# Second group's input norm in the first front, SyncE's last store behind the second list's row loads

### Which function is being tuned?

```python
x = x + mamba(layernorm(x), ...)            # inside: layernorm again, in_proj, conv, silu, scan, gate, out_proj, + its input
x = x + cross_attention(layernorm(x), ctx)  # softmax(x ctx^T) ctx
x = x + moe(layernorm(x), ...)
# moe: scores = softmax(x gate_w^T); top 6 of scores + gate_b
#      y[token] += scores[token, e] * (silu(x w1[e]^T) * (x w3[e]^T)) w2[e]^T   for the chosen e
#      + (silu(x ws1^T) * (x ws3^T)) ws2^T
```

### What was edited?

SyncE's `store_out(LAST)` moves from ahead of the weight loads of the loop's first refills to behind the row loads of the two opening experts and of the first three refills. The statistics and the application of the second group's first norm (`first_norm(1)`, `first_apply(1)`) move on VectorE from the first and second step of the first scan into the first front, around the first two channel blocks of the convolution; its roots (`front_root(1)`) move on GpSimd from the first scan to behind those of the first group.

```diff
@@ sync
             for q in range(FIRST, RING):
                 load_expert(q, opening[q - FIRST])
-            store_out(LAST)
...
                 load_rows(q, opening[q - FIRST])
             for q in range(RING - FIRST + 1):
                 refill(q, None, (load_rows,))
+            store_out(LAST)
             for q in range(RING - FIRST + 1, RING):
                 refill(q, None, (load_rows, load_expert))
@@ gpsimd
             def front(g):
                 front_root(g)
+                front_root(1)
...
                     if t:
                         gate(g, t - 1)
-
-                    if g == 0 and t == 0:
-                        front_root(1)
@@ vector
                 dve.tensor_copy(ones_b[:], ones).then_inc(s_small.sem, 1)
+                first_norm(1)
                 conv_taps(g, 0)
                 conv_taps(g, 1)
+                first_apply(1)
                 dt_before(g)
...
                     if t % 2 and g:
                         layer_out(g - 1, (t - 1, t))
-
-                    if g == 0 and t < 2:
-                        (first_norm, first_apply)[t](1)
                 add_inter(g, TILES - 1)
```

### What did one profiled run look like?

How to read it: one execution, slowest core, us unless ns; L and a number is a source line. 1 busy time by engine, 2 the same in 40 slices (tenths; PEclk the granted TensorE clock), 3 DMA queues, 4 the chain that set the end, 5 groups by cost and what they waited for, 6 DMA issues and landing times.

```text
span 494.2 us, 8112 instructions
## 1 busy us (share of the span) xinstructions
PE 415.3 (84%) x2164; PEld 289.2 (59%) x2164; DVE 276.5 (56%) x934; ACT 214.0 (43%) x579; POOL 223.2 (45%) x238
## 2 busy tenths in 40 slices
PE   1987989899899989989998989997899937999900
PEld 0445767544587754458775546886765616777700
DVE  4577644768964576895456589675534211544400
ACT  2469425455762555586255648513231102222200
POOL 3003732030253556744355475876477720455630
PEclk9999759989889999979998997999569976999965
DMA  8502541391100225000000001005701477898335
GB/s 249 164 1 79 177 143 53 107 337 40 26 2 0 97 74 172 3 24 1 32 14 2 3 3 26 2 1 167 232 1 15 113 178 246 263 267 256 81 58 114
DMA packets 37077, 47.25 MB, mean 96 GB/s; under 512 B 10183, under 2 KB 31988, under 8 KB 36560
## 3 DMA queue, kind: packets, MB, share of 16 engines
q1 hardware_dynamic: 28416, 42.38, 26.9%
q0 software_dynamic: 8624, 4.43, 5.3%
HBM read 29.07 MB, written 36.16 MB: 132 GB/s over the span
## 4 chain that ended last, share of the span: by engine, by line
PE 63%; DVE 16%; ACT 6%; issue 5%; POOL 4%; DMA 2%; SPq 1%; POOLq 0%; DVEq 0%; ACTq 0%
PE bank L1978 8%; PE bank L1678 6%; PE bank L1785 5%; PE bank L1665 5%; PE bank L1936 4%; PE bank L1778 4%; PE bank L1820 4%; PE bank L1638 3%; PE bank L1990 3%; PE bank L1966 2%; PE bank L1989 2%; PE bank L1901 2%; PE bank L1886 2%; PE bank L1766 2%; PE bank L1907 2%
## 5 line engine op out<-in xcount | busy, mean ns | idle before, releaser
L715 POOL DMA_INDIRECT expert_rows<-xf,slot_i x96 | 100.6, 1048 | 34.5 <-issue 25.7
L1160 DVE SCALAR_TENSOR_TENSOR conv<-raw,conv_w_s,conv 128x512 f32<-128x512 f32 x60 | 44.8, 750 | 16.5 <-ACT conv L897 14.9
L726 POOL TENSOR_TENSOR xdec<-xdt,e_end 128x512 f32<-128x512 f32 x15 | 20.7, 1381 | 68.1 <-issue 34.2
L1678 PE MATMUL bank<-xnt,w_in_s 128*128 128x512 f32 x80 | 43.1, 683 | 1.0 <-ACT xnt L878 1.0
L948 ACT ACTIVATE m_s<-bank,cum 128x128 f32<-128x128 f32 x128 | 35.1, 407 | 9.9 <-PE bank L1744 9.8
L1785 PE MATMUL bank<-xdt,m_s 128*128 128x64 f32 x256 | 33.9, 290 | 2.7 <-DVE m_s L1277 2.7
L1785 PEld LDWEIGHTS bank<-xdt,m_s 128*128 128x128 f32 x256 | 33.6, 209 | 3.4 <-DVE m_s L1277 3.0
L733 POOL TENSOR_TENSOR y_off<-y_off,zs 128x512 f32<-128x512 f32 x12 | 18.0, 1503 | 38.6 <-DVE y_off L1302 38.6
L1045 ACT ACTIVATE xdec<-bank 128x256 f32<-128x256 f32 x28 | 10.8, 385 | 53.1 <-PE bank L1966 53.0
L1820 PE MATMUL bank<-w_out_s,yg_t 128*128 128x256 f32 x128 | 29.8, 380 | 0.0
L1665 PE MATMUL bank<-w_in_s,xnt 128*128 128x512 f32 x64 | 28.5, 595 | 0.2 <-ACT zs L885 0.2
(11 more groups left out here) (218 smaller groups left out, 907.5 us busy)
## 6 DMA issues: line engine op xcount, KB each, us to landing
m_s<-w_main SPq DMA_DIRECT2D x16, 496.0 KB, 4.0
expert_rows<-blank SPq DMA_DIRECT2D x8, 642.0 KB, 3.9
y_off<-expert_rows SPq DMA_DIRECT2D x22, 160.5 KB, 3.8
expert_rows<-blank SPq DMA_DIRECT2D x4, 802.5 KB, 9.2
raw<-w_main SPq DMA_DIRECT2D x6, 496.0 KB, 3.2
conv<-w_main SPq DMA_DIRECT2D x6, 496.0 KB
x_s<-x SPq DMA_DIRECT2D x4, 512.0 KB, 4.4
out<-o_s SPq DMA_DIRECT2D x4, 512.0 KB, 2.9
```

Of the source, the lines that this page charges most:

```text
L715: pool.indirect_dma_start(out=rows_dram, out_offset=bass.IndirectOffsetOnAxis(ap=slot_i[:, b, t, k:k + 1], axis=0), in_=xf[:, b, t, :], in ...
L1160: dve.scalar_tensor_tensor(out=conv[:, c, :], in0=raw[:, c, j:j + GROUP], scalar=conv_w_s[:, c, j:j + 1], in1=conv[:, c, :], op0=ALU.mult, ...
L1678: ins = pe.matmul(DD[c % 2][:], w_in_s[:, k, INNER + c * P:INNER + (c + 1) * P], xnt[:, k, :], start=(k == 0), stop=(k == KD - 1))
```

### How long did it take before?

| | before |
|---|---|
| median of three runs | 493.25 us (492.91 to 500.19) |
| profiled execution, own time | 496.02 us |
| its span | 494.2 us |
| mean granted TensorE clock | 0.893 |
| busy: PE, DVE, ACT, POOL | 415.3, 276.5, 214.0, 223.2 us |

### What was predicted before the run?

The prediction took TensorE to bound both places, the finale's end and the first scan, and summed 493.25 - 9.6 - 1 - 2.1 - 1 + 0.5 to about 480 us, range 475 to 485.5.

### Faster or slower?

Faster: a run takes 3.7% less time than it did.

The kernel takes 477.17 us (median of four runs, 475.85 to 488.58; the highest was disturbed and is left out of the ratio) against 493.29 us before. The ratio is 0.9629, with a 95% interval of 0.954 to 0.9718; times 493.29 it makes 475.0 us.

A forecast was written before the change was run, and what follows sets the result against it.

The forecast's parts named there:

- terms for the store: End of finale and loop's start: 9.6 us from an earlier loop plus about 1 us of lower clock spared.
- terms for the norm: First scan and first front: 2.1 us of TensorE's wait and 1 us of clock gained, under 0.5 us lost.
- 9.6 us for the token rows: Finale's end: rows there by 401 if scatters land within 3 to 4 us, loop starting near 401.3, 9.6 us earlier.
- 1 us for a shorter stretch at lower clock behind the hole: Expert loop's start: TensorE's shorter idle time may spare about 1 us of lower clock.
- The 1 us for the clock at the loop's start: Expert loop's start: about 1 us of lower clock spared by a shorter TensorE idle time.
- 2.1 us for TensorE's wait in the first scan: First scan: TensorE's 2.12 us wait for VectorE's masked decay, behind the second group's norm, goes; counted as 2.1 us.
- 1 us more from a clock that falls less: First scan: besides the wait removed, TensorE's clock falls less, for 1 us more.
- under 0.5 us for the norm in the first front: First front: the norm fits VectorE's idle times of 2.13 and 3.21 us; loss under 0.5 us if second x lands by 19.
- The rival: Moved weight loads compete with scatters, late x stalls the front; rows gain only 3 us, about 489 us; within 2%: 0.17.

### Why the kernel became faster, and where the prediction was off

The main cause is the order of SyncE's issues at the end of the finale. Its last store waited for the layer's last tile until 399.3 us, and then three weight loads stood ahead of the token rows that the expert loop begins with; TensorE had nothing to do for 10.90 us. With the store moved alone the kernel took 484.23 us, ratio 0.9795 or 10.1 us of 493.3, and the idle time fell to 0.28 us; with the store moved only behind the weight loads, it gained 6.9 of those 10.1 us. The second cause is the norm's place in the first scan: with the norm moved alone the kernel took 487.89 us, ratio 0.986 or 6.9 us.

- Direction: right. Forecast were 480 us, within 475 to 485.5, and faster by over 2%. The median is 477.2 us; the ratio of 0.9629 gives 474.99, just under the lower edge. The step that was off is a size in the first scan: the prediction's terms for the store add up to 10.6 us, and the store alone gave 10.1; its terms for the norm add up to 2.6 us, and the norm alone gave 6.9.
- The prediction took 9.6 us for the token rows, which would wait only for GpSimd's scatters and land about when TensorE's own work ends, and 1 us for a shorter stretch at lower clock behind the hole: right in size, and the reasons held. The rows were issued 2.4 us after the last scatter's start (3 to 4 assumed), and TensorE's own work, not the rows, then set the loop's start.
- The 1 us for the clock at the loop's start was too small: the first 5.73 us of the loop shrank to 3.88, so 1.85 us came. But in the trace of the kernel after, GpSimd's last add starts 4.96 us after the last expert's result matmul, against 2.78 before, and 2.2 us were given back at the end. Whether that is the change's doing is open: this lag was 6.04 us with the store moved alone, 3.79 with the store moved only behind the weight loads and 2.78 with the norm moved alone, but 4.83 with extra matmuls in the first scan, where the store was at its old place and the hole was 10.08 us.
- The prediction counted 2.1 us for TensorE's wait in the first scan, for a masked decay that VectorE made behind the second group's norm: right. The wait is gone, and the matmuls that stood behind it start 2.65 us earlier.
- "1 us more from a clock that falls less": this step failed, in its size. The clock's share was 4.0 us. Before the change the granted clock stood at 0.91 in the microsecond from 63 and at 0.50 from 64 to 74, right behind the wait, so 12.1 us of the scan were run mostly at the lower of the two levels, 1.2 instead of 2.4 GHz; after the change the same work takes 8.10 us at full clock, and with the norm moved alone it takes 8.10 us too. The prediction priced the wait by its length, and the stretch behind it by a guess.
- That the wait brings the fall is shown in part only. In all three traces with the wait (before, the store moved alone, the store moved only behind the weight loads) the clock stood at 0.50 from 64 on; in the two with the norm moved it stayed at 1.00 from 52 to 78. With 16 extra matmuls in the wait and the norm at its old place the work took the same 8.10 us, and the kernel was faster by a ratio of 0.9923; but there the clock's earlier fall had come at 42 us instead of 50, ahead of those matmuls, and an idle time of 2.15 us just ahead of them was followed by no fall. What sets off the fall stays open.
- The prediction allowed under 0.5 us for the norm in the first front: right, 0.22 us. What was not foreseen is that the clock now fell earlier, at 38 us instead of 50, so the first scan began 2 us late; it also rose earlier, at 52 instead of 57, and by 56 us the loss was down to 0.18 us. With the norm moved alone it fell at 38 too; but with the extra matmuls it fell at 42, in a program that up to there is the one of before, so the moment of the fall is not set by the norm's place alone.
- Between the first scan and the finale's end a further 2.9 us of the trace's difference arose, at two spots where before's trace is at the lower clock (four projection matmuls at 98 us, 3.37 us against 1.88, and four shared-expert matmuls at 364 us, 3.55 against 1.94). The first goes with the norm: it took 1.88 us with the norm moved alone, and 2.91 to 3.37 in all four traces with the norm at its old place. The second is not shown to be the change's: it took 3.42 us with the norm moved alone, 3.54 with the store moved alone, and 1.94 with neither moved but with extra matmuls in the first scan.
- The rival, in which the earlier weight loads delay the scatters and a late second input stalls the front, for about 489 us, did not come: VectorE did wait 2.06 us for that input, but it was there by 18.6 us, and the rows landed before TensorE was free for them (0.24 us of idle time ahead of the loop).

### What carries over to other kernels?

An engine that issues transfers in order makes each wait a wait of all that follows it: put what nobody needs soon, such as a last store, behind the loads that the next stage opens with, and look at what else stands between the two. Price a stall of TensorE with the stretch behind it: read the granted clock there, since the lower level can cost more (4.0 us here) than the stall itself (2.1 us). Not every stall is followed by such a stretch, so this is a price to read from the trace and not a rule. When a stage starts earlier, check the engine that drains it: here the loop's results came 22.0 us earlier and the final merge 19.8.

### What was not expected of the hardware?

GpSimd's small operations of the norm's root ran slower in the front, beside VectorE's convolution. GpSimd's timeline of the kernel after, first group's root and then second group's:

```profile
6.42 1.04 POOL L686 TENSOR_TENSOR rstd<-var_eps,minus_half 128x4 f32<-128x4 f32 x1
...
7.82 0.20 POOL L690 TENSOR_TENSOR twice<-twice,mv 128x4 f32<-128x4 f32 x1
...
21.02 1.51 POOL L686 TENSOR_TENSOR rstd<-var_eps,minus_half 128x4 f32<-128x4 f32 x1
...
23.25 0.71 POOL L690 TENSOR_TENSOR twice<-twice,mv 128x4 f32<-128x4 f32 x1
...
24.83 1.01 POOL L694 TENSOR_TENSOR twice<-var_eps,minus_half 128x4 f32<-128x4 f32 x1
```

The power took 1.51 us instead of 1.04, a small product 0.71 instead of 0.20; the whole root took 5.8 us (20.33 to 26.11) instead of 3.5 (6.14 to 9.67), and VectorE waited 1.52 us for it. The Trainium skill, "GPSIMD Engine Reference", section "Specifications", says that GpSimd shares its interfaces to on-chip memory with VectorE and contends with VectorE instructions that have two inputs there. This trace agrees: the convolution's operation reads two such inputs, the slow operations start within its 20.16 to 24.69, and the second power, begun behind it at 24.83, took 1.01 us, as in the first group's root.

An idle time of TensorE alone does not tell that its clock will fall. Before the change, 2.12 us of it were followed by half clock; with 16 extra matmuls put into the first scan of the kernel before, TensorE stood idle for 2.15 us up to 57.48, with the extra work from 58.69 on, and ran on at a granted clock of 1.00. TensorE's timeline of that run:

```profile
53.38 1.95 PE L1790 MATMUL bank<-xdt,m_s 128*128 128x64 f32 x16
57.48 0.45 PE L1756 MATMUL bank<-state,c_t 64*128 64x256 f32 x1 [2.15 <-DVE y_off L1295]
...
58.69 3.84 PE L1779 MATMUL bank<-skip_diag,conv 128*128 128x128 f32 x32
62.37 1.06 PE L1783 MATMUL bank<-skip_diag,conv 128*128 128x128 f32 x8
63.26 1.90 PE L1790 MATMUL bank<-xdt,m_s 128*128 128x64 f32 x16
```

The 16 extra matmuls show as 32 rows, as each matmul of this line's shape shows as two, and take 3.84 us, all at full clock.
